# A quarter of the second query projection moves from step 2 to step 3 of the attention round

**Profile.** How to read it: one execution, slowest core, us unless ns; L and a number is a source line. 1 busy time by engine, 2 the same in 40 slices (tenths; PEclk the granted TensorE clock), 3 DMA queues, 4 the chain that set the end, 5 groups by cost and what they waited for, 6 DMA issues and landing times. The chain is left out here.

```text
span 2932.9 us, 86191 instructions
## 1 busy us (share of the span) xinstructions
PE 2704.8 (92%) x27500; PEld 1813.8 (62%) x27500; DVE 2088.1 (71%) x5509; ACT 2092.2 (71%) x5577; POOL 1182.1 (40%) x1737
## 2 busy tenths in 40 slices
PE   1889779699999999999999999999999999999987
PEld 1454444366666666666666666666666666666663
DVE  5667767577777777777777777777777777777763
ACT  4545645377777777777777777777777777777762
POOL 4010110354445444444544444444544544444422
PEclk7899999799999999999999999999999999999998
DMA  5646546533333343433333434333334433333324
GB/s 182 194 142 227 179 164 201 205 128 124 118 124 127 118 161 124 155 118 118 120 125 111 170 131 137 118 118 119 127 122 161 155 124 118 118 120 126 122 81 133
DMA packets 116658, 408.20 MB, mean 139 GB/s; under 512 B 16338, under 2 KB 41234, under 8 KB 83090
## 3 DMA queue, kind: packets, MB, share of 16 engines
q0 software_dynamic: 38720, 273.17, 27.4%
q1 hardware_dynamic: 77906, 134.63, 13.9%
HBM read 352.17 MB, written 47.19 MB: 136 GB/s over the span
## 5 line engine op out<-in xcount | busy, mean ns | idle before, releaser
L1194 DVE COPY SS<-SN 128x32 f32<-128x32 f32 x512 | 176.3, 344 | 404.1 <-PE bank L100 383.6
L1207 DVE SCALAR_TENSOR_TENSOR PH<-SS,st,PH 128x544 f16<-128x544 f32 x512 | 461.1, 901 | 2.0 <-ACT PH L1141 1.2
L1141 ACT ACTIVATE PH<-SS,st 128x544 f16<-128x544 f32 x512 | 382.5, 747 | 107.7 <-DVE st L1203 101.1
L98 PE MATMUL bank<-PT,KV 128*128 128x128 f16 x2048 | 370.8, 220 | 34.3 <-ACT PT L1148 34.3
L1099 ACT ACTIVATE SS<-SS,st 128x544 f32<-128x544 f32 x512 | 389.5, 761 | 0.1
L1195 DVE CUSTOM_DVE_ANT_0 SS<-bank,MK,mnew 128x512 f32<-128x512 f32 x512 | 381.0, 744 | 0.0
L1354 PEld LDWEIGHTS bank<-ident,PH 128*128 128x128 f16 x4096 | 290.7, 98 | 130.9 <-issue 18.8
L100 PE MATMUL bank<-PT,KV 128*128 128x128 f16 x2048 | 369.7, 219 | 0.0
L99 PE MATMUL bank<-PT,KV 128*128 128x128 f16 x2048 | 369.7, 219 | 0.0
L1147 ACT ACTIVATE PT<-bank 128x512 f32<-128x512 f32 x512 | 303.1, 592 | 74.0 <-PE bank L1355 73.8
L1354 PE MATMUL bank<-ident,PH 128*128 128x128 f16 x4096 | 341.1, 219 | 1.5 <-DVE PH L1207 1.5
(11 more groups left out here) (278 smaller groups left out, 7561.6 us busy)
## 6 DMA issues: line engine op xcount, KB each, us to landing
bg_raw<-in_bulk SPq DMA_DIRECT2D x75, 512.0 KB, 4.5
w_split<-bg_split SPq DMA_DIRECT2D x80, 256.0 KB
W<-w_split SPq DMA_DIRECT2D x40, 512.0 KB, 6.0
kv_split<-bg_split SPq DMA_DIRECT2D x128, 128.0 KB
VN<-VH SPq DMA_DIRECT2D x256, 32.0 KB, 1.8
YT<-in_x SPq DMA_DIRECT2D x5, 1024.0 KB, 6.3
x_rows<-X SPq DMA_DIRECT2D x4, 1024.0 KB, 4.3
KV<-kv_split,ic POOLq DMA_INDIRECT x256, 5.8
```

The costliest lines, as they stand in the source:

```text
L98: pe.matmul(psum, left(0), right(0), start=first, stop=False, skip_group_check=True)
L1141: act.activation(PH[:, j % 2, 0, :], SS[:, j % 2, :], ACT.Copy, scale=st[:, j % 2, 4:5]).then_inc(s["ph_hi"], 1)
L1207: dve.scalar_tensor_tensor(PH[:, j % 2, 1, :], SS[:, j % 2, :], st[:, j % 2, 4:5], PH[:, j % 2, 0, :], ALU.mult, ALU.subtract).then_inc(s[ ...
```

**Timings so far.**

| what | before |
|---|---|
| median time of three runs | 2928.68 us (2925.49 to 2929.84) |
| the profiled execution's own time | 2934.7 us |
| its span | 2932.9 us |
| TensorE matmul busy | 2704.8 us, 92% |
| VectorE busy | 2088.1 us, 71% |
| ScalarE busy | 2092.2 us, 71% |
| GpSimd busy | 1182.1 us, 40% |
| mean granted TensorE clock | 0.975 |

**Task.**

```python
q = _rmsnorm(jnp.einsum('bsd,ed->bse', x, Wq).reshape(bsz, seqlen, HQ, D), q_norm_w)
k = _rmsnorm(jnp.einsum('bsd,ed->bse', x, Wk).reshape(bsz, seqlen, HK, D), k_norm_w)
v = jnp.einsum('bsd,ed->bse', x, Wv).reshape(bsz, seqlen, HK, D)
q, k = _rope(q, pos), _rope(k, pos)
k_all = jnp.concatenate([kc, k], axis=1)          # kc, vc: gathered from the cache
v_all = jnp.concatenate([vc, v], axis=1)
scores = jnp.einsum('bqhd,bkhd->bhqk', q, k_all) * SCALE
probs = jax.nn.softmax(jnp.where(valid[:, None, None, :], scores, -1e+30), axis=-1)
o = jnp.einsum('bhqk,bkhd->bqhd', probs, v_all).reshape(bsz, seqlen, HQ * D)
return jnp.einsum('bse,de->bsd', o, Wo)
```

**Patch.** The last of the four chunks of the second query projection leaves slot 2 and stands at the head of slot 3 on TensorE, behind the key transposes of step 3; the signal that the projection is done goes with it. On ScalarE the squares of that projection move in step 3 from a place behind the exponential to one behind the evacuations of the probabilities and the keys.

```diff
@@ ScalarE, step(n, j, first, last)
-                    if j in (1, 2, 3) and not last:
+                    if j in (1, 2) and not last:
                         slot(n, j - 1, n + 1)
                     if not (first and j == 0):
                         o_evac(n if j > 0 else n - 1, m - 1, (j - 1) % J)
...
                     pt_evac(m, j)
                     if not (last and j >= J - 3):
                         kt_evac(m + 3, j + 3)
+                    if j == 3 and not last:
+                        slot(n, j - 1, n + 1)
                     if j in (3, 4, 5) and not last:
                         slot(n, j, n + 1)
@@ TensorE
-                def project(nn, bank, w, cols, g):
-                    for c in range(KC):
+                def project(nn, bank, w, cols, g, chunks=range(KC)):
+                    for c in chunks:
                         last = mm3(pe, bank[:, 0:WQ], lambda h: res["x3T"][:, h, c, ds(g * P, P)],
                                    lambda h: w[:, h, c, cols:cols + WQ], c == 0, c == KC - 1)
                     return last
@@ TensorE, slot(n, j, nn)
                     if j == 2:
                         pe.wait_ge(s["rope"], nn * 3 + 1)
                         pe.wait_ge(s["vh_lo"], nn + 1)
-                        project(nn, PB[0], wq, WQ, g).then_inc(s["q_mm"], 1)
+                        project(nn, PB[0], wq, WQ, g, range(KC - 1))
                     if j == 3:
+                        project(nn, PB[0], wq, WQ, g, (KC - 1,)).then_inc(s["q_mm"], 1)
                         pe.wait_ge(s["roped"], nn * 3 + 1)
```

**Forecast.** TensorE was taken to bound the attention, which fills most of the span. Of 0.47 us a round won at its hole, about 0.25 is given back; 0.22 us kept over 63 rounds is 14 us, so 2915 us, range 2899 to 2934.

**Outcome.** The edit hardly moved the run time (+0.42%).

| what | before | after |
|---|---|---|
| median time of five runs | 2928.82 us (2925.49 to 2929.87) | 2939.96 us (2936.36 to 2947.60) |
| ratio, 95% interval | | 1.0042 (1.0024 to 1.0060) |
| the profiled execution: its time, its span | 2934.7, 2932.9 us | 2936.36, 2934.6 us |

The change makes the kernel slower by 0.42%, about 11 us. The profiled execution of before (2934.7 us) was slower than any of its five runs and that of after was the fastest of its five, so their spans differ by 1.7 us only; the length of a round is a safer guide. One instruction of VectorE, the copy of the new keys' scores, comes once a round. First that copy in the kernel before, then in the kernel after: count, shortest, median and longest duration in ns, first and last start in us.

A forecast was written before the change was run, and what follows sets the result against it.

The forecast's parts named there:

- TensorE's hole of 0.47 us a round at the weighing of step 4 would close: TensorE, wait for the probability evacuation: three projection matmuls (0.65 us) fill it, winning 0.47 us a round, 29 us in all.
- the rotation would come about 0.25 us later: VectorE, second query: squares now follow the key evacuation, end near 1517.8, so rotation begins some 0.25 us after 1517.57.
- the later rotation would give back only 0.25 of the 0.47 us: VectorE and ScalarE chain through step 5 to step 6's score products: about 0.25 us a round given back.
- The sum: Per round: 0.47 us won at TensorE's hole, about 0.25 given back, 0.22 kept in 63 rounds, 14 us.
- 0.22 us were to be kept: Net gain of each of 63 rounds, 14 us in all, so 2915 us.
- GpSimd's addition would come earlier and free the copy: GpSimd's addition (1519.73 to 1521.01), seemingly holding VectorE's 1.54 us copy, comes about half a microsecond earlier.
- The strongest way to the other side: GpSimd's addition not earlier: later rotation reaches steps 5 and 6, hole moves, 0.25 us a round, 2945 us; slower: chance 0.17.

**Why the prediction was wrong.**

- **Main cause.** The change puts the four squares, 1.56 us of ScalarE, in series between the end of the second query projection and VectorE's rotation of it. Before, the squares ended at 1515.27 us and the rotation began at 1517.57, held by VectorE's own work; in the changed kernel VectorE waits on the squares, 88.4 us in 56 rounds, where it did not wait at all. Everything that follows the rotation in VectorE's order comes later, and TensorE waits 58.8 us in 57 rounds at the first output product of step 4, while its waits at the weighing fell from 29.5 to 2.1 us. With three of the four moved squares left out, the changed kernel took 2896.28 us instead of 2939.96; with the same three left out of the kernel before, 2922.13 instead of 2925.38.
- **That TensorE's hole of 0.47 us a round at the weighing of step 4 would close: right.** 29.5 us of waits became 2.1. By the starts of its matmuls TensorE gained 0.65 us there, the whole chunk.
- **That the rotation would come about 0.25 us later: right for the round that was read, wrong for the others.** Measured from the round's first projection, its start went from 16.89 us (1500.68 to 1517.57) to 17.21 us (1503.11 to 1520.32), 0.32 us later. But the prediction read one round, from 1500 to 1536 us, and that is of a kind that makes up 32 of 56. In the other 24, where GpSimd did not hold VectorE, the rotation began 0.75 us sooner, and there it now comes 1.07 us later.
- **That the later rotation would give back only 0.25 of the 0.47 us: the step that failed.** The sum took the first effect on TensorE to be in steps 5 and 6, and so let GpSimd's addition make up for the delay on the way. It left out the first output product of step 4, which waits on the low half of the new keys, made right behind the rotation. In the round that was read that wait had no slack: before the change the product started 0.25 us after the low half ended, after it 0.26 us. In the 24 rounds of the other kind it had 0.55 us, less than the 1.07 us by which the rotation moved. So the saving was lost at once: TensorE, 0.65 us ahead at the weighing, was 0.41 us behind at the output product on average, and still 0.16 us at step 6. The round grew by 0.14 us, (2822.9 - 560.0) / 63 = 35.92 us against 35.78, where 0.22 us were to be kept. Rounds of the kind that was read lost 0.07 us (35.83 to 35.90), the others 0.27 (35.63 to 35.90), so most of the loss lies in rounds that the prediction did not look at.
- **That GpSimd's addition would come earlier and free the copy: right for the round that was read, and not enough.** Counted from the first projection the addition starts 0.32 us earlier, not half a microsecond (19.05 us, 1500.68 to 1519.73, became 18.73, 1503.11 to 1521.84): it no longer follows the gather but waits for the late rotation. The copy of the new keys' scores went from 1.54 to 0.85 us; in the 24 rounds of the other kind it had taken 0.18. It comes behind the low half of the new keys, so it could not help at the output product. In steps 5 and 6 TensorE won back 0.25 of the 0.41 us; how much of that is the copy's doing, no run shows alone. In both timelines the copy ends 0.04 to 0.05 us after the addition (1521.06 after 1521.01 before, 1523.14 after 1523.10 now). The Trainium skill, page "SBUF — State Buffer", section "SBUF: two separate sides", says that VectorE and GpSimd share a port pair as an exclusive lock: for some of VectorE's instructions, a float32 copy within SBUF among them, whichever engine starts first has it for the whole instruction, and the other is blocked. The changed kernel agrees: the copy starts 0.45 us behind the addition and is held. In the kernel before, the low half of the probabilities agrees too (1.53 us where GpSimd started first, 0.79 where VectorE did), but the copy's row starts 0.21 us ahead of the addition's, while GpSimd's gather (1518.64 to 1519.70) was still running, so the rows don't settle who came second there.
- **The strongest way to the other side named the right mechanism, the hole that merely moves, with the wrong place and condition.** It gave 2945 us if GpSimd's addition did not come earlier; the addition did come earlier in such a round, and the kernel took 2939.96 us all the same. That the two times lie close is luck.
- **Is it the output product's wait alone, then? No.** With the new keys served before the squares and the rotation, the wait at the output product vanished and the kernel took 2943.44 us: the hole stood at the weighing of step 5, 49.3 us in 56 rounds, behind the rotation, the reciprocal, the probabilities and their evacuation. Several points of TensorE hang on the rotation.
- **Each half alone is worse.** With the squares moved alone the kernel took 2981.31 us; with the chunk moved alone, in a single run, 3162.88, since the evacuations then queue behind squares that can't start before the late chunk. The two moves belong together, and together they cost 0.42%.
- **Open.** What decides in a round of the kernel before whether GpSimd or VectorE comes first, and whether the share of the two kinds differs from run to run, is not known; one trace shows 32 to 24. Whether the rotation could run beside the squares wasn't tried: both read the same PSUM bank. The Trainium skill, page "PSUM — Partial Sum Buffer", section "PSUM bank collisions raise a hardware error", says that two engines must not access one bank in the same partitions at once, reads included. No run here shows it.

**What to carry to other kernels.**

A hole in the busiest engine is worth its length only if nothing behind it is bound by another engine: before filling it, list every wait of the next steps and the slack that each has, the waits for a free bank among them. Work that looks like filler can be the head of a chain; ask what starts only when it ends, and how long that has been waiting for it so far. A start that follows the end of another engine's instruction at the same short distance in many rounds and in two kernels (here 0.25 and 0.26 us) points to a wait without slack, even where the profile calls it "issue" or shows none; the code tells whether there is one. And read more than one round: here 24 of 56 rounds had 0.55 us of slack and a rotation 0.75 us sooner than the round from which the sum was made.

**What the runs showed of the hardware.**

- With the chunk moved alone, TensorE stood idle for 2.98 us in front of the weighing, and the granted clock was 0.55 over the next 3 us, so most of that stretch ran at the lower of its two levels (1.2 and 2.4 GHz); then it was 1.00 again. Over 800 to 2800 us the mean was 0.95 there. In the changed kernel, with its hole of 1.03 us, it stayed at 1.00 in the same stretch.
- The copy of 128 x 32 elements on VectorE took 0.18 us alone, and 0.85 us (changed kernel), 1.54 (before) and 1.69 (changed kernel with three squares left out) where it ended right behind GpSimd's addition: an early start of VectorE's work can be eaten by the neighbour that it now meets.
- Where GpSimd's scaling (128 x 512) started 0.09 us ahead of VectorE's low half of the probabilities (128 x 544), VectorE's instruction took 1.53 us and GpSimd's 1.04; where VectorE started 0.26 us ahead, it took 0.78 us and GpSimd's 1.43. One and the same kernel, the one before, had 32 rounds of the first kind and 24 of the second.
